# Attention with exact row maxima: other order of the diagonal units, other pacing of the maxima, other rounds

## The edit

- In the causal layers the three narrow diagonal units of a cell are spread between its other units, where they stood at its end.
- The due times of the maxima are worked out in modelled time (a round costs 0.45 plus its width, a maximum a fixed part plus its width) instead of by number of steps and rounds.
- In layer a a token m takes one due step at most, unless the next is over 0.4 rounds late.
- The rounds: layer a goes from m s p m s p to m s m p s, layer b to m s p s m, both with the value product whole; layer c keeps its round.

```diff
-CELL = "mspmsp"
-CELL_FIRST = "msmspp"
-HALVES = CELL.count("p")
-LEAD = 3
+ROUND = {"a": ("msmps", "msmsp"), "b": ("mspsm", "mspsm"), "c": ("mspmsp", "msmspp")}
+LATE = {"a": 0.4, "b": None, "c": None}
+LEAD, RAMP = 3, 6
+OVERHEAD, FIXED, EXTRA = 0.45, 0.2, 0.0
...
-            for sb in range(BPC * (c + 1) if causal else NB):
+            for sb in self.spread(c) if causal else range(NB):
...
+    @staticmethod
+    def spread(c):
+
+        whole, narrow = [*range(BPC * c + 1)], [*range(BPC * c + 1, BPC * (c + 1))]
+        order = []
+        for i, sb in enumerate(whole):
+            order.append(sb)
+            while narrow and len(whole) * (len(narrow) - 3) + 3 * i + 2 >= 0 and (i + 1) * 3 > (3 - len(narrow)) * len(whole):
+                order.append(narrow.pop(0))
+        return order + narrow
...
+        length = [OVERHEAD + (CH - off) / CH for _, _, off in self.units]
+        start = np.concatenate([[0.0], np.cumsum(length)])
+        rounds = np.arange(-RAMP, self.n_unit + 1)
+        clock = np.concatenate([np.arange(-RAMP, 0) * length[0], start])
+        time_of = lambda x: float(np.interp(x, rounds, clock))
...
-            marks.append((self.first[n] - LEAD, len(ahead)))
+            for step in ahead[len(costs):]:
+                w = min(CH, (step[1] + 1) * P - step[2] * CH) if step[0] == "ar" else self.jobs[step[1]][5]
+                costs.append((1 if step[0] == "ar" else 2) * (FIXED + w / CH))
+            costs[-1] += EXTRA
+            marks.append((time_of(self.first[n] - LEAD), sum(costs)))
...
-            due.append((max(round_of(k + 1), soonest), step))
+            at = float(np.interp(spent, [y for _, y in pace], [x for x, _ in pace]))
+            due.append((max(float(np.interp(at, clock, rounds)), soonest), step))
...
-                    while at < len(due[0]) and due[1][at] <= u + seen["m"] / order.count("m"):
+                    now, taken = u + seen["m"] / order.count("m"), 0
+                    while at < len(due[0]) and due[1][at] <= now and (taken < 1 or late is None or due[1][at] < now - late):
+                        taken += due[0][at][0] != "neg"
...
-                        size = (CH - off) // HALVES
+                        size = (CH - off) // L.halves
```

More of the change, by code:

```diff
@@ L85, in __init__ @@
         self.name, self.causal, self.zeros, self.rope = name, causal, zeros, rope
+        self.order, self.order_first = ROUND[name]
+        self.halves = self.order.count("p")
         self.cells = [(c, g) for c in range(NC) for g in range(NG)]
@@ L139, in plan @@
     def plan(self):
-        ahead, marks = [], []
+        ahead, marks, cost = [], [], 0.0
+        length = [OVERHEAD + (CH - off) / CH for _, _, off in self.units]
[3 more added lines that the diff above has]
+        time_of = lambda x: float(np.interp(x, rounds, clock))
+        costs = []
         for n, (c, g) in enumerate(self.cells):
@@ L153, in plan @@
             pace.append(max(marks[marks.index(pace[-1]) + 1:], key=lambda m: ((m[1] - y0) / (m[0] - x0), m[0])))
-        round_of = lambda k: float(np.interp(k, [y for _, y in pace], [x for x, _ in pace]))
-        due, soonest = [], -LEAD
-        for k, step in enumerate(ahead):
+        due, soonest, spent = [], -LEAD, 0.0
+        for step, cost in zip(ahead, costs):
+            spent += cost
             if step[0] == "max":
@@ L169, in plan @@
         due = [step for _, step in sorted(due, key=lambda x: x[0])], [at for at, _ in sorted(due, key=lambda x: x[0])]
-        self.steps, at = [], 0
+        at, late = sum(x <= 0 for x in due[1]), LATE[self.name]
+        self.steps = due[0][:at]
         for u in range(self.n_unit + LAG):
             k = u - LAG
-            order = CELL_FIRST if k > 0 and k in self.first else CELL
+            order = self.order_first if k > 0 and k in self.first else self.order
             seen = {"m": 0, "s": 0, "p": 0}
@@ L910, in attention @@
                                      skip_group_check=True)
-                        if half == HALVES - 1:
+                        if half == L.halves - 1:
                             ins.then_inc(L.pv_done, 1)
@@ L1011, in attention @@
                             sc.activation(EM[:, n % 2], MX[:, n % 2], ACT.Exp, scale=-1.0).then_inc(L.weight_done, 1)
-                    if step[0] == "pv" and step[2] == HALVES - 1 and step[1] in L.last:
+                    if step[0] == "pv" and step[2] == L.halves - 1 and step[1] in L.last:
                         n = L.last.index(step[1])
```

## The computation

```python
# layer a: causal by multiplication, so masked scores count as 0
q, k, v = x @ Wq, x @ Wk, x @ Wv                  # 16 heads of 16
scores = einsum('bthd,bshd->bhts', q, k) * tril(ones(T, T))
out = einsum('bhts,bshd->bthd', softmax(scores / T ** 0.5), v) @ Wo

# layer b: full, two score products of 8 features, their difference
score = softmax(attn1 - lam * attn2)              # no mask
out = 0.8 * einsum('bhts,bshd->bthd', score, v) @ W_proj

# layer c: causal with -inf, scores with a rotary part of 64 features that all heads share
scores = (einsum('bhtd,bhsd->bhts', q, k) + einsum('btd,bsd->bts', qr, kr)[:, None]) / scale
out = einsum('bhts,bhsd->bhtd', softmax(where(mask, -inf, scores)), v) @ Wo
```

## The kernel as it stood

| | |
|---|---|
| time, median of 2 | 2842.07 us (2833.69 to 2850.44) |
| time of the profiled execution | 2824.06 us |
| its span | 2822.1 us |
| mean granted TensorE clock | 0.898 |
| TensorE matmul busy | 2581.3 us (91%) |
| VectorE busy | 1899.9 us (67%) |
| ScalarE busy | 1307.3 us (46%) |
| GpSimd busy | 170.9 us (6%) |

### Profiler output for the unedited kernel

How to read it: one execution, slowest core, us unless ns; L and a number is a source line. 1 busy time by engine, 2 the same in 40 slices (tenths; PEclk the granted TensorE clock), 3 DMA queues, 4 the chain that set the end, 5 groups by cost and what they waited for, 6 DMA issues and landing times.

```text
span 2822.1 us, 46301 instructions
## 1 busy us (share of the span) xinstructions
PE 2581.3 (91%) x17992; PEld 1285.6 (46%) x17992; DVE 1899.9 (67%) x4253; ACT 1307.3 (46%) x2582; POOL 170.9 (6%) x559
## 2 busy tenths in 40 slices
PE   7699999999999999699999999976879999999995
PEld 5354444434655565334444444343344445444444
DVE  5657777843455434889999999838647677566608
ACT  2235566673111111078888888850024444445551
POOL 0321110100000000000000000000011101000000
PEclk9557787877999999699999999998759999999998
DMA  8300000000000002700000000002721000000000
GB/s 246 100 26 18 13 11 3 7 1 19 1 0 1 15 1 80 153 7 13 12 8 13 13 7 7 2 16 62 221 60 32 13 9 13 7 2 7 2 31 31
DMA packets 61404, 90.54 MB, mean 32 GB/s; under 512 B 13440, under 2 KB 25984, under 8 KB 61056
## 3 DMA queue, kind: packets, MB, share of 16 engines
q1 hardware_dynamic: 61184, 87.57, 11.3%
HBM read 54.76 MB, written 31.46 MB: 31 GB/s over the span
## 4 chain that ended last, share of the span: by engine, by line
PE 56%; DVE 34%; DMA 3%; SPq 3%; issue 2%; ACT 1%; DVEq 0%; ACTq 0%
DVE MP L1240 22%; PE PS L908 13%; PE PS L697 11%; PE PS L842 8%; PE PS L879 7%; PE PS L890 6%; PE PS L799 4%; PE PS L888 2%; DVE JUNK L1237 2%; DVE WC L1237 2%; PE PS L863 1%; SPq L468 1%; ACT PF L1008 1%; SPq L479 1%; DVE ST L1069 1%
## 5 line engine op out<-in xcount | busy, mean ns | idle before, releaser
L1008 ACT ACTIVATE PF<-PS 128x512 f32<-128x512 f32 (+3 forms) x2304 | 1169.2, 560 | 828.4 <-PE PS L890 399.6
L1240 DVE TENSOR_REDUCE MP<-PS 128x2 f32<-128x1024 f32 x704 | 852.2, 1224 | 81.7 <-PE PS L842 77.1
L908 PE MATMUL PS<-PF,VX 128*32 128x256 f32 (+3 forms) x9216 | 738.5, 400 | 0.0
L842 PE MATMUL PS<-KFR,QRR 48*128 48x512 f32 (+3 forms) x1920 | 498.3, 524 | 73.4 <-DVE MP L1240 29.4
L879 PE MATMUL PS<-QRR,KFR 50*128 50x512 f32 (+3 forms) x1920 | 420.2, 434 | 18.0 <-DMA QRR<-MR 10.7
L842 PEld LDWEIGHTS PS<-KFR,QRR 48*128 48x128 f32 x1920 | 196.4, 205 | 433.3 <-issue 243.9
L908 PEld LDWEIGHTS PS<-PF,VX 128*32 128x32 f32 x9216 | 195.5, 113 | 355.4 <-issue 260.1
L651 POOL TENSOR_SCALAR_AFFINE_SELECT PF<-PF 128x128 f32<-128x128 f32 x512 | 146.8, 295 | 2189.9 <-ACT PF L1008 2183.7
L879 PEld LDWEIGHTS PS<-QRR,KFR 50*128 50x128 f32 x1920 | 197.9, 203 | 101.1 <-ACT PF L1008 70.6
L697 PE MATMUL PS<-HT,WA 128*128 128x512 f32 x512 | 221.1, 592 | 0.0
L890 PE MATMUL PS<-WAR 128*128 128x512 f32 (+3 forms) x640 | 220.3, 427 | 0.0
(11 more groups left out here) (138 smaller groups left out, 2210.9 us busy)
## 6 DMA issues: line engine op xcount, KB each, us to landing
KFR<-parts_a_k SPq DMA_DIRECT2D x96, 64.0 KB, 3.0
KFR<-parts_b_k SPq DMA_DIRECT2D x96, 64.0 KB, 3.7
KFR<-parts_c_k SPq DMA_DIRECT2D x96, 64.0 KB, 3.1
QRR<-parts_a_q SPq DMA_DIRECT2D x78, 64.0 KB, 2.3
QRR<-parts_b_q SPq DMA_DIRECT2D x78, 64.0 KB, 2.4
QRR<-parts_c_q SPq DMA_DIRECT2D x78, 64.0 KB, 2.3
parts_a_q<-PF SPq DMA_DIRECT2D x8, 512.0 KB, 3.5
parts_a_k<-PF SPq DMA_DIRECT2D x8, 512.0 KB, 4.0
```

The source lines that it names most:

```text
L842: ins = mm(bank(slot + h, w), Q[rows, t0:t0 + P], KS[rows, o:o + w], start=True, stop=True)
L908: ins = mm(PS[32 * j:32 * j + 2 * DH, 7 * CH + t0:7 * CH + t0 + size], VX[:, v0:v0 + 2 * DH], PT[:, u % SETS, j, t0:t0 + size], start=firs ...
L1008: sc.activation(PT[:, u % SETS, j, off:CH], bank(4 + e % RING2, CH - off), ACT.Exp).then_inc(L.exp_done, 1)
L1240: ins = v.reduce_max(dst, src, AX.X)
```

## Expected

The prediction took layer a to have no full engine and a clock that often fell, layer b to be bound by VectorE and layer c by TensorE. It summed 2842 - 45 + 5 - 3 to about 2799 us, range 2750 to 2848.

## Measured

Slower: a run takes 3.0% more time than it did.

The changed kernel is slower. Median of 11 runs 2933.6 us (2887.39 to 2985.53), against 2828.83 us for the kernel before in 10 runs beside it. The ratio is 1.030, 95% interval 1.024 to 1.036; timed again beside seven other runs of the kernel before it was 1.045, 1.038 to 1.053. (The first ratio leaves out the slower of the changed kernel's widely scattered runs; by the medians it is 1.037.) The profiled execution took 2933.05 us.

The account below looks back on a forecast made before the run.

Parts of the forecast that it names:

- 45 us off in layer a: Layer a: spreading narrow units and pacing maxima by length evens out clock falls; 100 us at most, under half expected.
- 5 us on in layer b: Layer b, bound by VectorE: the new round comes out just even; 5 us more, between 15 less and 25 more.
- 3 us off in layer c: Layer c, bound by TensorE at full clock: order and pacing take no work from it; 0 to 5 us less.
- The sum: Layer b's round: score, whole value product, second score, about 1.9 us, against two maxima of 2.47 less some 0.55 us latency.
- the idea behind the forecast: Layer a: spreading narrow units and pacing maxima by length evens out TensorE's and VectorE's thin stretches; 45 us off.
- The way to the other side: Layer a's clock falls as often; bunched maxima starve VectorE by 0.1 us in each of layer b's 256 rounds; near 2865 us.

## Afterwards

### Why the prediction was wrong

Forecast were 2799 us and a small gain: 45 us off in layer a, 5 us on in layer b, 3 us off in layer c. Measured were 2933.6 us against 2828.83 us, outside the range of 2750 to 2848 us. Times of single layers below are from one traced execution each. In a round, m is a place for maxima, s a pair of scores and p a value product, whole or half.

**The main cause, about half of the loss, is layer b's new round (m s p s m, the value product whole, for m s p m s p with halves).** With it alone in the kernel before, the kernel took 2851.1 us against 2803.18 us and layer b took 775.0 us, against 719.2 us before; with it alone taken out of the changed kernel, layer b went from 775.6 to 720.6 us. On one chip, side by side, the changed kernel took 2934.66 us and the one with layer b's round put back 2873.33 us: 61 of 126 us. Of the 56 us that layer b grew by in the trace, 30 lie in its fifteen cells with maxima, most of it 2.0 us a cell in which scores wait for free banks, and 26 in its last cell, where most of it is the low clock.

**The step that failed for layer b: only TensorE and the two slots of the maxima were put into the round.** The sum set 1.9 us between two maxima against what the slots allow and came out even. It left out the three banks that hold scores. A round has two pairs of scores, and with three banks each pair needs one that the first exponential of the pair before must have left. From a score's start it takes 0.54 us until its exponential starts, 0.60 us for the exponential and 0.04 us more until the next score starts: at these lengths and full clock, at least 1.18 us between any two pairs. (Before the change the last cell of layer b, without maxima, ran at just this, with a pair each 1.18 to 1.19 us; two lines of it stand below.) Half a product fits into that: before, a pair came each 1.24 us, the length of a maximum on VectorE, with TensorE nearly full as well (busy for 77.52 of 80 us). The whole product does not: 0.43 us of score and 1.00 us of product make 1.43 us of one gap, the other gap keeps its 1.18 us with little in it, and 1.43 + 1.18 = 2.61 us is the round, measured at 2.61. VectorE needs 2.47 us. Two runs show that it is this loop. With the exponentials cut to half of their columns (0.38 us each) the cells fell from 44.0 to 42.0 us, with the product still whole and the maxima still back to back. With one maximum moved into the long gap (m s m p s), so that the maxima stand apart, they grew to 46.5 us.

By the Trainium skill, Perfetto Trace Analysis, section Optimization Strategy, a gap that repeats through a stretch on the engine that should be saturated can mean that PSUM or SBUF lacks room for the next tile. The trace agrees: VectorE's gap of 0.26 us comes back in each round of layer b, and what is missing is a free score bank. A fourth score bank was not tried: the maxima's two slots take four banks of PSUM, the scores three and the output one, which is all eight that the kernel has.

**What the sum had no term for at all: layer b's last cell.** It has no maxima left to make, since they run a cell ahead. Before, TensorE filled it with scores and half products in turn and it took 35.2 us; now 61.2 us, 26 of the 56 us. The windows of the last cell, before and after, and the two stretches of 5 us after in which the clock fell:

```profile
1833.70:1868.90 35.20, 31.74 (x316) 10.94 (x314) 0.68 (x2) 30.86 (x58) 0.00 (x0) 1.00 0.01 2
```
```profile
1880.00:1885.00 5.00, 2.79 (x17) 0.91 (x15) 0.28 (x1) 3.25 (x6) 0.00 (x0) 0.88 0.01 3
1885.00:1890.00 5.00, 4.31 (x18) 0.97 (x20) 0.00 (x0) 2.71 (x6) 0.00 (x0) 0.50 0.00 0
```
```profile
1891.40:1952.60 61.20, 52.21 (x190) 12.16 (x190) 0.68 (x2) 32.01 (x60) 0.00 (x0) 0.50 0.00 0
```

TensorE was busy for 2.79 of 5 us, the clock fell from 2.4 to 1.2 GHz, and it stayed there for 68 us, to the end of the layer. The longest pause in these 5 us stands before the last cell's first score, which waited 2.05 us for the rows of its maxima to arrive by DMA; before the change that wait was 1.26 us, and the clock held. At the low clock a round is the same loop with longer scores and products:

```profile
1884.56 0.29 PEld L906 LDWEIGHTS PS<-QRR,KFR 50*128 50x128 f32 x2 [2.05 <-DMA QRR<-MR]
```
```profile
1919.97 0.29 PEld L906 LDWEIGHTS PS<-QRR,KFR 50*128 50x128 f32 x2 [1.66 <-ACT PF L1035]
...
1921.45 0.29 PEld L906 LDWEIGHTS PS<-QRR,KFR 50*128 50x128 f32 x2 [1.19 <-ACT PF L1035]
...
1922.17 0.20 PEld L935 LDWEIGHTS PS<-PF,VX 128*32 128x32 f32 x8 [0.44 <-ACT PF L1035]
...
1924.03 0.29 PEld L906 LDWEIGHTS PS<-QRR,KFR 50*128 50x128 f32 x2 [1.66 <-ACT PF L1035]
```

The last cell before the change, at full clock, from one pair of scores to the next:

```profile
1845.88 0.19 PEld L879 LDWEIGHTS PS<-QRR,KFR 50*128 50x128 f32 x2 [0.60 <-ACT PF L1008]
...
1847.07 0.19 PEld L879 LDWEIGHTS PS<-QRR,KFR 50*128 50x128 f32 x2 [0.60 <-ACT PF L1008]
```

After the change, at the low clock, it is 1.48 us from second to first score, 0.72 us to the product, 1.86 us for it: 4.06 us a round. At full clock it would be 2.61 us, against 2.37 us before (two pairs at 1.18 to 1.19 us): over the cell's sixteen rounds that is about 4 of the 26 us, by estimate, and the low clock is the rest. The Trainium skill, TensorE: Matmul & The Clock Gate, section What's actually happening, says that the array's clock has two states and that recent activity sets which one holds; the trace agrees, with 1.00 and then 0.50 for 61 us. The fall goes with the whole product: in all five traced executions with it in layer b the clock fell in or just ahead of the last cell (which took 47.9 to 61.3 us), in none of the six with halves (35.1 to 35.2 us). The DMA wait is not needed for it. With layer b's round set to m s m p s that wait was 1.06 us, the clock held for 22 of the last cell's 47.9 us, and then fell in the middle of regular rounds, 26 us after that wait, with TensorE busy for 3.77 of the 5 us before:

```profile
1930.00:1935.00 5.00, 3.77 (x24) 0.98 (x24) 0.00 (x0) 4.13 (x9) 0.00 (x0) 1.00 0.00 0
1935.00:1940.00 5.00, 4.18 (x18) 1.14 (x22) 0.00 (x0) 2.79 (x7) 0.00 (x0) 0.53 0.00 0
```

Whether the wait of 2.05 us brought the fall on sooner in the changed kernel, and what kept the clock low, was not isolated.

**Layer a: the gain was not there.** Forecast were 45 us off; the traces of the two kernels show 28 us on, 610.3 against 582.3 us. That 28 us is a loss is not shown: layer a's old code took 582.3 and 613.7 us in two traces, its new code 594.9 to 645.4 us in six. What is shown is that 45 us were not gained. The step that failed is in part the same one: I asked what spreading and pacing give and took the new round, with its whole product, to be free. TensorE's loads for scores in layer a waited 195.2 us in all for exponentials, against 28.4 us before, and a full round took 2.84 us in the same round m s m p s when layer b had it, at full clock, against the 2.47 us that two maxima take. So although the clock was higher in layer a (0.74 for 0.71), the layer did not shorten. With layer a's round put back too, and its limit of one due step at a token taken out, the waits fell to 34.6 us and layer a took 570.3 us, 12 us less than before: the sign of the forecast, a quarter of its size, in one execution, and less than this layer moves by itself. How much of the whole this round costs is less sure too: the timed ratios, 1.015 with it put back too and 1.023 and 1.030 with layer b's alone put back, have intervals that touch.

**Spread and pacing were taken to be a gain without the new rounds, and they were none.** With only these two left of the change the kernel took 2858.21 us against 2818.51 us, a ratio of 1.015 (1.005 to 1.025). The spread alone made it 1.029 of before, the pacing by time alone 1.038. So spreading the narrow units does pay, by 59 us, once the maxima are paced by time, and costs when they are not; the idea behind the forecast holds only in that half. In both of the kernels with one of the two layer a takes 630 us, 17 us more than the longer of the two traces of its old code. That fits with a schedule in which narrow units and maxima must be moved as one, but the single stalls behind it were not isolated.

**Layer c: forecast 3 us off, measured 21.7 us on.** Its old code took 713.1 and 712.3 us in two traces, its new code 727.6 to 758.6 us in seven, so here the loss is clear. The step that failed, that order and pacing take no work from a layer bound by TensorE, missed that pacing can add pauses. With the spread alone the last four cells took 64.7, 64.7, 63.3 and 52.9 us, where before they took 64.9, 64.8, 63.8 and 51.3 us; with pacing too 66.7, 68.1, 63.4 and 52.9 us, 6 us more than before in the sum. TensorE's longest wait for a maximum's slot grew from 1.0 to 1.6 us, and all such waits by 6 us; over the cells of the last three chunks, before, and with only layer b's round put back:

```profile
PEld PS L842 <- DVE MP L1237: 45.6, 111, 1.0
```
```profile
PEld PS L869 <- DVE MP L1264: 51.5, 118, 1.6
```

In executions in which the clock was low for longer in layer c (mean 0.90 and less, against 0.94 before), it took 742 to 764 us; that it was these pauses that dropped the clock is not shown. Why the pacing bunches maxima there was not isolated.

What held: layer b's maxima ran end to end before the change (1.235 us each), and the value product's and scores' lengths on TensorE were about right. The way to the other side was named with the right place, maxima starved by 0.1 us in each of layer b's 256 rounds, and nearly the right size: a round grew by 0.14 us. But it blamed the bunching of the maxima, which stayed when the exponentials were cut to half and the loss in these rounds went, it had no term for the last cell, and it ended near 2865 us.

### What to carry to other kernels

Before merging pieces of work on an in-order engine, write down every ring that the round goes through, the score banks as well as the maxima's slots, and for each the closed loop of start, latency, consumer and release; a round is as long as the sum of its gaps, each at least the ring's loop, so even gaps are worth more than fewer instructions. Look separately at stretches where one kind of work has run out, here the last cell of a layer: there the same order leaves TensorE with long pauses, and nearly half of the loss can be a clock that falls and stays low to the end of the stretch. Where the clock makes one layer's time scatter by 30 us, time the variants side by side on one chip and read the mechanism from full-clock stretches. And when a change has several parts, try each alone and both together: here two parts that each cost time cost less together than either alone.

### What the runs showed of the hardware

- At the same code, layer a took 582.3 us in one execution and 613.7 us in another, at mean granted clocks of 0.71 and 0.66.
- The clock can stay at 1.2 GHz for a whole 61 us with TensorE shown busy for 52.21 of 61.20 us, while at 2.4 GHz the same cell was held with 31.74 of 35.20 us. With layer b's exponentials cut to half of their columns the cell ran on at 1.2 GHz with TensorE busy for 4.53 of 5 us; before the change it ran at 2.4 GHz with 4.54 of 5 us. So at the low clock the same work looks busier, and here the busy share alone does not tell at which clock the engine runs on:

```profile
1900.00:1905.00 5.00, 4.53 (x22) 0.98 (x14) 0.00 (x0) 1.32 (x4) 0.00 (x0) 0.50 0.00 0
```
```profile
1850.00:1855.00 5.00, 4.54 (x48) 1.41 (x44) 0.00 (x0) 4.60 (x9) 0.00 (x0) 1.00 0.02 3
```

- With layer b's round set to m s m p s the clock fell in the middle of a steady loop, with TensorE busy for 3.77 of the 5 us before and no idle time of it over 0.8 us in the 26 us since the last DMA wait.
- A whole value product of 512 columns cost TensorE 1.00 us in layer b, against about 0.57 us for a half one: two halves cost only some 0.14 us more than the whole, and merging them saved nothing here, as another loop set the round.
